# A fused conv-attention and mixture-of-experts block: first layers in fp32 on row halves, routing weights partly by DRAM, products of two experts at a time

### What does this kernel compute?

```python
x = x + conv_ref(ln_over_channels(x), ...)         # x: (4, 64, 16, 16)
t = tokens(x)                                      # (4, 256, 64)
t = t + ffn_ref(layernorm(t), ...)
# conv_ref: 16 of 64 channels: group norm, q, k, v, softmax attention over 256 positions;
#           the other 48 pass; silu; 64x64 projection with batch norm
# ffn_ref, E = 8 experts, 64 -> 128 -> 64:
probs = softmax(xf @ gate_w + gate_b); cw = top 2 of probs, else 0
for e in range(8):
    acc += cw[:, e] * (gelu(xf @ W1[e] + b1[e], approximate=False) @ W2[e] + b2[e])
```

### Which lines change?

- First layers are fp32 products of W1 and TN, one on rows 0 to 63 (image 0) and one on rows 64 to 127 (image 1), two steps at a time over two banks. The splits are gone.
- The residual X and the bias enter elsewhere: SUM starts from X; the projection with its bias b2 (as 16 spare rows of the projection weights against the turned routing weights) is accumulated in bank 3 and joined at the end. For experts 4 to 7 of the second stream the sum is made by products with the identity.
- Routing weights of stream 0, experts 0 to 3, are spread by TensorE as before; all others are stored to DRAM (16 rows) and read back broadcast over 64 partitions.
- VectorE multiplies two experts in one instruction (128 x 512). b2 is no longer added there.
- The softmax of the gate uses tanh of the Gelu table: exp(x) = (1 + tanh(x/2)) / (1 - tanh(x/2)).
- Scores alternate between the two images; projection weights are prepared on GpSimd; one square, one RD and Y2 move to VectorE; ScalarE's Gelu table is loaded by hand.
- The turning of stream 1's routing weights stands behind second layers 0 and 1.

```diff
             def scores(j):
                 for t in range(NT):
+                    for i in range(PAIR):
+                        mm = nc.tensor.matmul(front(j)[S_BANK[i]][:, t * N:(t + 1) * N],
+                                              Q[rows_of(i), j, t * P:(t + 1) * P], K[rows_of(i), j, :], ...)
...
             def hidden(n):
-                both = XS[:, j, :, :].rearrange("p i n -> p (i n)")
-                nc.tensor.matmul(hidden_bank(n)[:, :], W1H[:, e, :], both, start=True, stop=False)
-                nc.tensor.matmul(hidden_bank(n)[:, :], W1L[:, e, :], both, start=False, stop=True)
+                for m in (n, n + 1):
+                    for i in range(PAIR):
+                        last = nc.tensor.matmul(hidden_out(m)[:, i, :], W1[rows_of(i), STEPS[m][1], :],
+                                                TN[rows_of(i), j, :], start=True, stop=True)
...
+            def gather(n):
+                pe.wait_ge(S["t_ok"], t_done(n))
+                last = nc.tensor.matmul(ACC[1], ident[:, :], T[:, n, :], start=False, stop=(n == ON_PE[-1]), ...)
...
-            each(hidden, 0, 1, 2, 3, 4, 5, 6)
-            by_expert(0)
...
-            each(second, 13, 14, 15)
+            logits(0)
+            each(hidden, 0, 2)
+            logits(1)
+            each(hidden, 4, 6)
+            by_expert(0)
+            hidden(8)
+            plain(0)
+            each(weights, 0, 1)
+            each(second, 0, 1)
+            by_expert(1)
+            each(second, 2, 3, 4, 5, 6, 7)
+            each(hidden, 10, 12, 14)
+            each(second, 8, 9, 10, 11, 12, 13, 14, 15)
+            plain(1)
+            each(gather, *ON_PE)
...
+            # SyncE
+            def spread(j, e, count, ok):
+                for i in range(PAIR):
+                    sp.dma_start(CW[rows_of(i), j, e:e + count, :].rearrange("p e n -> p (e n)"),
+                                 scratch[j, i, e:e + count, :].rearrange("e n -> (e n)").unsqueeze(0).broadcast_to(
+                                     [C, count * N])).then_inc(S[ok], 16)
+            sp.wait_ge(S["row0_ok"], 1)
+            sp.dma_start(scratch[0].rearrange("i e n -> (i e) n"), Y1[rows, 0, :]).then_inc(S["rows0_out"], 16)
+            sp.wait_ge(S["rows0_out"], 16)
+            spread(0, PICKED, 4, "cw0_in")
+            sp.wait_ge(S["rows1_out"], 16)
+            spread(1, 0, 4, "cw03_in")
+            spread(1, 4, 4, "cw47_in")
...
+            # ScalarE
+            nc.scalar.preload_act_table_set("gelu_and_others")
+            half_tanh(0)
+            gelu(0, 1, 2, 3, 4)
+            half_tanh(1)
+            act.wait_ge(S["cwT_mm"], 1)
+            nc.scalar.copy(Y1[rows, 0, :], ROWS[0][rows, 0:N]).then_inc(S["row0_ok"], 1)
+            nc.scalar.copy(cwT[:, :], ROWS[0][0:CR, 0:N]).then_inc(S["hi_ok"], 1)
+            gelu(5)
+            weights_out(0)
+            weights_out(1)
+            gelu(6, 7)
+            act.wait_ge(S["row1_ok"], 1)
+            act.dma_start(scratch[1].rearrange("i e n -> (i e) n"), Y1[rows, 1, :]).then_inc(S["rows1_out"], 16)
+            gelu(8, 9, 10, 11, 12, 13, 14, 15)
...
+            # VectorE
+            def routed(n):
+                ... # waits for y_mm and for cw_act, cw0_in, cw03_in or cw47_in
+                nc.vector.tensor_tensor(T[:, n:n + 2, :].rearrange("p e n -> p (e n)"), bank[Y_AT[n]][:, :],
+                                        CW[:, j, e:e + 2, :].rearrange("p e n -> p (e n)"), ALU.mult)
+            def result(j):
+                nc.vector.scalar_tensor_tensor(OUT[:, j, :], ACC[j], pb[:, :], SUM[:, last, :], ALU.add, ALU.add)
```

More of the change, by code:

```diff
@@ L89, in build @@
         later = sb("later", [P, E, E])
-        CR = PAIR * 2 * E
-        pick = sb("pick", [CR, E, PAIR, C], F32R)
+        RE = PAIR * E
+        CR = 3 * RE
+        rows = slice(2 * RE, 3 * RE)
+        pick = sb("pick", [CR, PICKED, PAIR, C], F32R)
         inv_a = sb("inv_a", [P, 3 * QK + 3])
@@ L154, in build @@
         rank = sb("rank", [P, STREAMS, GR, E])
-        cw = sb("cw", [P, STREAMS, GR, E])
-        cws = sb("cws", [P, STREAMS, NT, CR], F32R)
-        cwT = sb("cwT", [CR, STREAMS, N], F32R)
+        cw = sb("cw", [P, STREAMS, NT, CR // RE, RE])
+        cwT = sb("cwT", [CR, N], F32R)
+        scratch = nc.dram_tensor("cw_rows", (STREAMS, PAIR, E, N), F32)
+        XC = sb("XC", [P, N])
+        half = sb("half", [P, STREAMS, GR, E])
+        below = sb("below", [P, STREAMS, GR, E])
+        above = sb("above", [P, STREAMS, GR, E])
         STEPS = [(j, e) for j in range(STREAMS) for e in range(E)]
@@ L186, in build, with hidden_out, expert_out, t_done @@
         S_BANK = (1, 2)
-        PT_BANK = (3, 1)
+        PT_BANK = (3, 2)
+        RD_BANK = 1
         PT_ON_DVE = (0, 1, 2)
[L189 to L195, removed]
-        top = slice(0, C + QK)
[L198 to L207, removed]
+        CB = [bank[2], bank[4]]
+        ROWS = [bank[2], bank[5]]
+        ACC = [bank[3][:, 0:N], bank[3][:, N:2 * N]]
+        HB = [slice(0, 2), slice(6, 8), slice(4, 6), slice(0, 2), slice(6, 8), slice(0, 2), slice(6, 8), slice(4, 6)]
+        top = slice(0, C + QK)
+        def hidden_out(n):
+            return banks[:, HB[n // 2], n % 2 * N:(n % 2 + 1) * N]
+        Y_AT = {0: 2, 2: 4, 4: 5, 6: 2, 8: 0, 10: 1, 12: 6, 14: 7}
+        PAIRS = list(Y_AT)
+        def expert_out(n):
+            return bank[Y_AT[n // 2 * 2]][:, n % 2 * N:(n % 2 + 1) * N]
+        def t_done(n):
+            return PAIRS.index(n // 2 * 2) + 1
         def weights_of(k):
-            j, e = STEPS[2 * k]
-            return CW[:, j, e:e + 2, :].rearrange("p e n -> p (e n)"), CB[SPREAD.index(k) % 2][:, :]
+            return CW[:, 0, 2 * k:2 * k + 2, :].rearrange("p e n -> p (e n)"), CB[k][:, :]
         def rows_of(i):
@@ L238, in differences, with beaten @@
                                   S[f"diff{j}_ok"], 1)
+        def beaten(engine, ops, j):
+            engine.wait_ge(S[f"diff{j}_ok"], 1)
+            ops.tensor_tensor(beats[:, j, :, :, :], diff[:, j, :, :, :],
+                              later[:, :, :].unsqueeze(1).broadcast_to([P, GR, E, E]),
+                              ALU.is_gt).then_inc(S["beats_ok"], 1)
         @block.sync
@@ L280, in _ @@
                                             [P, len(PROJ) * PAIR, C]), ALU.mult).then_inc(S["proj_ok"], 1)
[L281 to L297, removed]
@@ L300, in _ @@
-            pool.wait_ge(S["xh1_ok"], PAIR)
+            pool.wait_ge(S["proj_ok"], 2)
+            pool.wait_ge(S["w2_in"], 16)
+            nc.gpsimd.tensor_copy(pw_bd[rows, ATT, :, :], W2[rows, E:E + PAIR, :]).then_inc(S["b2_ok"], 1)
+            pool.wait_ge(S["b2_ok"], 1)
             differences(pool, nc.gpsimd, 1)
+            pool.wait_ge(S["hi_ok"], 1)
             pool.wait_ge(S["diff1_ok"], 1)
[L303 to L307, removed]
@@ L308, in _ @@
-            pool.wait_ge(S["xl1_ok"], PAIR)
-            for n in range(ON_POOL):
-                add(pool, nc.gpsimd, n)
-            pool.wait_ge(S["t_ok"], ON_POOL + 2)
-            nc.gpsimd.tensor_tensor(SUM[:, ON_POOL, :], T[:, ON_POOL, :], T[:, ON_POOL + 1, :], ALU.add).then_inc(
-                S["pair_ok"], 1)
+            nc.gpsimd.tensor_tensor(cwT[rows, :], Y1[rows, 0, :], cwT[rows, :].bitcast(F32), ALU.subtract).then_inc(
+                S["lo_ok"], 1)
+            pool.wait_ge(S["lo_ok"], 1)
@@ L316, in _ @@
+            for n in ON_POOL:
+                add(pool, nc.gpsimd, n)
+                if n == 3:
+                    pool.wait_ge(S["sum0_ok"], 4)
+                    pool.wait_ge(S["four_ok"], 1)
+                    nc.gpsimd.tensor_tensor(SUM[:, 4, :], SUM[:, 3, :], half_sum[:, 2, :], ALU.add).then_inc(
+                        S["sum0_ok"], 1)
         @block.scalar
@@ L414, in _, with half_tanh, gelu, weights_out @@
                 nc.scalar.activation(R[:, j, :], LN[:, j, :], ACT.Exp, scale=-0.5).then_inc(S["r2_ok"], 1)
-            act.wait_ge(S["tn_ok"], 1)
-            nc.scalar.copy(XS[rows_of(0), 0, 0, :], TN[rows_of(0), 0, :]).then_inc(S["xh00_ok"], 1)
-            for j in range(STREAMS):
+            nc.scalar.preload_act_table_set("gelu_and_others")
+            def half_tanh(j):
                 act.wait_ge(S["lg_ok"], j + 1)
[L420 to L425, removed]
-                    if after == n:
-                        act.wait_ge(S["cwb_mm"], k + 1)
-                        nc.scalar.copy(*weights_of(k)).then_inc(S["cw_act"], 1)
+                nc.scalar.activation(half[:, j, :, :], lg[:, j, :, :], ACT.Tanh, scale=0.5).then_inc(S["half_tanh"], 1)
+            def gelu(*steps):
+                for n in steps:
+                    act.wait_ge(S["h_mm"], n + 1)
+                    nc.scalar.activation(G[:, n, :].rearrange("p (i t) -> p i t", i=PAIR), hidden_out(n), ACT.Gelu,
+                                         bias=b("b1")[:, STEPS[n][1]:STEPS[n][1] + 1]).then_inc(S["g_ok"], 1)
+            def weights_out(k):
```

(195 more changed lines are left out.)

265 lines of the change are left out of this document (121 added, 144 removed).

### What does the profiler show before the change?

The page is one execution under the profiler, slowest core; times in us unless marked ns, Lnnn a source line. Parts: engine busy times, 40 slices in busy tenths (PEclk is TensorE's granted clock), DMA queues, the critical chain, the costliest instruction groups (busy, mean ns, idle before and its releaser), DMA issues.

```text
span 55.0 us, 890 instructions
## 1 busy us (share of the span) xinstructions
PE 48.5 (88%) x258; PEld 33.0 (60%) x258; DVE 33.7 (61%) x114; ACT 33.8 (61%) x78; POOL 24.4 (44%) x40
## 2 busy tenths in 40 slices
PE   3999959859999999999999999999999999999000
PEld 1996538629599667575797777645543536464000
DVE  3629566899857816930599970989633324349930
ACT  1823896976996073499915998099199671980000
POOL 4695000002689999100056830008764548188400
PEclk9999999999955699999995579999999999999999
DMA  0587610000000000000000000000000000200002
GB/s 0 153 223 260 253 49 0 0 0 0 0 0 6 0 0 0 6 12 0 0 0 0 0 0 0 0 0 0 0 0 12 0 0 0 95 0 0 0 0 95
DMA packets 1156, 1.60 MB, mean 29 GB/s; under 512 B 128, under 2 KB 896, under 8 KB 1152
## 3 DMA queue, kind: packets, MB, share of 16 engines
q1 hardware_dynamic: 1008, 1.43, 8.2%
q10 hardware_dynamic: 144, 0.12, 0.8%
HBM read 1.29 MB, written 0.26 MB: 28 GB/s over the span
## 4 chain that ended last, share of the span: by engine, by line
PE 73%; DVE 11%; ACT 6%; issue 3%; DVEq 0%
PE bank L933 15%; PE bank L894 11%; PE bank L895 8%; PE bank L777 6%; PE bank L922 5%; PE bank L706 4%; PE bank L765 4%; PE bank L714 3%; PE bank L750 2%; ACT L408 2%; PE bank L726 2%; PE bank L834 2%; PE bank L795 2%; ACT SQ L402 2%; DVE Z L569 2%
## 5 line engine op out<-in xcount | busy, mean ns | idle before, releaser
L688 DVE SCALAR_TENSOR_TENSOR T<-bank,PB,CW 128x256 f32<-128x256 f32 x16 | 7.3, 484 | 6.9 <-PE bank L933 5.5
L424 ACT ACTIVATE G<-bank,PB 128x512 f32<-128x512 f32 x16 | 10.2, 695 | 1.6 <-PE bank L895 1.4
L230 POOL TENSOR_TENSOR SUM<-T,SUM 128x256 f32<-128x256 f32 x10 | 7.3, 730 | 4.8 <-DVE T L688 4.2
L933 PE MATMUL bank<-G,W 128*64 128x256 f32 x64 | 8.7, 393 | 0.0
L894 PE MATMUL bank<-XS,W1H 128*128 128x512 f32 x16 | 8.0, 499 | 0.1
L895 PE MATMUL bank<-XS,W1L 128*128 128x512 f32 x16 | 7.1, 445 | 0.0
L428 ACT COPY CW<-bank 128x512 f32<-128x512 f32 x7 | 4.0, 586 | 3.3 <-PE bank L922 3.3
L933 PEld LDWEIGHTS bank<-G,W 128*64 128x64 f32 x64 | 3.8, 136 | 3.4 <-issue 1.4
L894 PEld LDWEIGHTS bank<-XS,W1H 128*128 128x128 f32 x16 | 3.6, 226 | 2.0 <-ACT G L424 0.8
L277 POOL TENSOR_TENSOR pw_bd<-pw,own 128x256 f32<-128x256 f32 x1 | 0.6, 612 | 8.5 <-DVE pwc L540 8.5
L372 ACT ACTIVATE PX<-bank,nmax 128x256 f32<-128x256 f32 x8 | 3.7, 473 | 0.8 <-DVE nmax L551 0.8
(11 more groups left out here) (142 smaller groups left out, 96.9 us busy)
## 6 DMA issues: line engine op xcount, KB each, us to landing
W<-in_w SPq DMA_DIRECT2D x1, 512.0 KB, 5.1
X<-in_x SPq DMA_DIRECT2D x2, 128.0 KB, 2.7
W<-in_w SPq DMA_DIRECT2D x1, 256.0 KB, 5.2
out_y<-SUM SPq DMA_DIRECT2D x2, 128.0 KB, 1.7
PA<-in_pack_a ACTq DMA_DIRECT2D x1, 118.5 KB, 2.9
PB<-in_pack_b SPq DMA_DIRECT2D x1, 118.0 KB, 3.4
```

Of the source, the lines that this page charges most:

```text
L230: ops.tensor_tensor(SUM[:, n, :], T[:, n, :], SUM[:, n - 1, :] if e else XR[:, j, :], ALU.add).then_inc(S[f"sum{j}_ok"], 1)
L424: nc.scalar.activation(G[:, n, :], hidden_bank(n)[:, :], ACT.Gelu, bias=b("b1")[:, e:e + 1]).then_inc(S["g_ok"], 1)
L688: nc.vector.scalar_tensor_tensor(T[:, n, :], YB[n % 3][:, 0:N], b("b2")[:, e:e + 1], CW[:, j, e, :], ALU.add, ALU.mult).then_inc(S["t_ok"], 1)
L933: last = nc.tensor.matmul(YB[n % 3][rows_of(i), 0:N], W2[:, e, :], G[:, n, i * N:(i + 1) * N], start=True, stop=True)
```

### What were the times without the change?

| | us |
|---|---|
| median of three executions (57.2 to 57.43) | 57.24 |
| the profiled execution's own time | 57.12 |
| its span | 55.0 |
| busy: PE, PEld | 48.5, 33.0 |
| busy: DVE, ACT, POOL | 33.7, 33.8, 24.4 |
| last second layer ends on PE (chain of waits) | 51.06 |
| mean granted TensorE clock | 0.938 |

### What was expected?

TensorE was taken to bind the second half: from 25 us, 19.3 of work and 2 of waits end it at about 46.3; result and store 2.6 give a span of 48.9, plus 2.1 outside: 51.0 us, range 48.8 to 54.0.

### What happened to the run time?

Change in run time: -8.5%.

| | before | after |
|---|---|---|
| median time, us | 57.34 (57.2 to 57.58) | 52.93 (52.09 to 53.41) |
| again, on a second chip, us | 57.01 (55.57 to 57.41) | 52.46 (51.52 to 52.73) |
| the profiled execution's time, its span, us | 57.12, 55.0 | 53.03, 51.3 |
| normalised stream 0 (TN) starts, us | 26.69 | 23.26 |
| first layers start, us | 29.15 | 24.41 |

The ratio after to before is 0.915 (interval 0.902 to 0.927), on the second chip 0.933 (0.918 to 0.948). Executions of one kernel differ by the clock granted to TensorE, full (2.4 GHz) or for some microseconds half (1.2 GHz): where it was full throughout, before took 55.5 to 55.7 us and after 51.5 to 52.2; where its mean was 0.92 to 0.94, before took 57.0 to 57.4, and at 0.956 to 0.967 after took 52.7 to 53.4.

A forecast was written before the change was run, and what follows sets the result against it.

The forecast's parts named there:

- TensorE binds the second half: Second half of the kernel: TensorE was said to bind it, from the normalised stream at 26.69 us to the last second layer at 51.06.
- The two products run side by side: First layers: two fp32 products on the two row halves of the array overlap, estimated at 0.43 us a layer.
- 6.9 us for the first layers against 10.1 on the chain: First layers on TensorE: sixteen interleaved layers take 6.9 us, where the chain had 10.1 before the change.
- The front comes 1.5 us forward: Ahead of the normalised stream: interleaved scores, projection weights off VectorE and squares off ScalarE bring it some 1.5 us forward, to about 25.
- The interleaved scores: Ahead of the normalised stream: interleaving the scores was to take about 0.8 us less for each stream.
- TensorE ends at 46.3: TensorE's work from 25 us: 19.3 us of products and adds plus 2 us of waits, ending at about 46.3.
- no term for the late weights: Second stream's weights by DRAM: forecast to land at 43 to 46 us, just where they begin to hold the last products.
- the 48.9 forecast: End of the kernel: result and store take 2.6 us after TensorE's end, to a span of 48.9 us.

### Why was the prediction right, and which steps of it were not?

**The main cause.** The kernel went from about 57.1 to 52.7 us for two reasons. First, the split of the operands ahead of the first layers is gone: with the first layers and their split alone put back the kernel took 54.66 us instead of 52.46, 2.2 us. Second, the part ahead of the experts is shorter, and in the traces it no longer has a stretch at half clock: with the front alone put back the kernel took 54.84, 2.4 us. With both put back it took 57.19, the time of before (57.01). All the rest (weights by DRAM, products of two experts, identity adds, b2 by spare rows, the order of TensorE's work) came out at nothing by the medians. At full clock alone the 3.6 us between 55.6 and 52.0 are 2.3 for the first layers, about 0.7 for the front and about 0.65 for the rest; the last two rest on one execution, of 54.92 us. A likely reason why the rest gives so little is that the weights by DRAM come late: with them there early the changed kernel took 50.08 us, 2.0 us less at full clock and 2.4 by the medians. What they cost in the kernel with both parts put back was not measured.

**"TensorE binds the second half": right.** With both products of each first layer on one half, TensorE got 6.9 us more and the kernel took 57.52 us, at full clock 56.3 against 51.5 to 52.2. About 4.4 of the 6.9 us reached the end; the wait for the late weights hid much of the rest.

**"The two products run side by side": right.** A layer took 0.48 us, on one half alone 0.91. I had read 0.43 from four scores that took 1.24 us instead of four times 0.41. The Trainium skill says the same in "TensorEngine Tiling (Array Packing)", Key Properties: different tiles can load weights and multiply in parallel. The traces agree, with 0.48 against 0.91 us.

**"6.9 us for the first layers against 10.1 on the chain": wrong, on both sides.** They took 7.7 us. And the 10.1 us were not the price of two passes. At full clock and one layer behind another the two passes of 512 columns take 0.46 to 0.48 us, what the two fp32 halves take; that is 7.4 us for sixteen. Another 1.7 us was the clock (granted clock 0.51 from 29.0 to 32.5 us, where each pass took 0.43 us instead of 0.23). The last 1.0 us was the order: five times in the kernel before a first layer follows on a product of another kind, and such a group of one or two layers takes 0.2 us more, though at full clock. Here a single one takes 0.67 us on the chain of before, with a second layer behind it (start us, us):

```profile
40.86 0.43 PE bank L894
41.29 0.24 PE bank L895
41.53 0.58 PE bank L933 x4
```

The changed kernel has longer groups, and its second layers took 7.4 us in all where they had taken 8.1. What the first layers gave is the wait ahead of them, from TN to first layer: 3.0 us in the kernel with the split back, 1.15 without it. (In the kernel before it was 2.5 us, and TensorE filled it with small products until 29.02 us, when the split ended too.) They gave 0.8 us ahead of TN as well: while GpSimd split W1, two instructions of VectorE took 0.86 and 0.94 us instead of 0.35 and 0.42, and TN came 14.0 us after the first scores instead of 13.2.

**"The front comes 1.5 us forward": too small.** TN began at 23.26 instead of 26.69 us, 3.4 earlier. The first scores began at 10.08 instead of 10.49 us, but this 0.4 us is no gain: in the other profiled executions they began at 10.1 and 10.8 us with the old front and at 10.3 to 11.0 with the new. From the first scores to TN it is 13.2 us instead of 16.2, and 13.2 again in the three other traces without the split. The interleaved scores, which I gave 0.8 us a stream, gave 0.1: the first stream's four products took 1.14 us instead of 1.24, since the old order already overlapped in the middle. The gain is elsewhere. The projection's bias and weights left VectorE, and from the first scores to the first exponential it is 2.0 us instead of 2.4. The second stream's scores no longer wait for the centred bias and the gates no longer stand between the exponentials; from the first to the last exponential it is 3.2 instead of 3.9. From there to TN it is 8.05 instead of 9.9. And the clock: TensorE was at half clock from 15.4 to 18.7 us before and at full clock there after. All three profiled kernels with the old front had such a stretch, from 14.2, 15.4 and 16.3 us, none of the five with the new one; but the kernel before also had executions at full clock throughout. With the old first layers in both, and at full clock, the old front cost only 0.4 to 0.9 us more (54.92 against 54.0 and 54.5). How much of the 2.4 us is order and how much is clock stays open: at a mean clock of 0.967 it was 1.1 to 1.6 us. What makes the clock fall there is open too. TensorE had been busy without a gap for 2.2 to 3.7 us. Ahead of that it had waited 0.62 or 0.63 us for VectorE's projection bias (until 12.34 us before), a wait that no trace with the new front has; whether it matters was not tried.

**"TensorE ends at 46.3": the total from TN on came out, by terms that balanced.** From TN to the end of the second layers I had 19.6 us; it was 19.4. The first layers took 7.7 us where I had 6.9, and the small products 3.1 with one projection still to come where I had 2.6 for all. The second layers took 7.4 where I had 8.1, and the waits were 1.1 where I had 2.

**The step that failed: no term for the late weights.** I wrote that they would land at 43 to 46 us, "just where it begins to hold the last products", and put nothing into the sum for it, nor a lower clock behind the wait. They landed at 44.07. TensorE waited 1.65 us and then ran the adds at half clock, 3.67 us instead of 1.89. Where the weights were early, the wait was gone and the adds were at full clock. In the profiled execution the span was 2.4 us longer than the 48.9 forecast: the front gave 1.7 more than I had, and from the end of the second layers to the end it took 8.7 us where I had 4.3, namely 1.65 of waiting, 2.0 of adds at the lower clock and 0.6 of a projection that I had counted earlier. So 51.0 was forecast, 52.9 came, and that it lies in the range is in part luck: two errors went opposite ways.

Why the weights are late: the rows are ready at 33.96 us. The store of 16 KB took 3.44 us; it was issued while the first stream's reads were in flight, which moved data until about 35.2 us. The same store took 1.4 us in the kernel with slower first layers, where it came after them, and 5.2 us beside the 1.5 MB of reads of the kernel with the weights early. The Trainium skill has it in "DMA: Bandwidth & Descriptors", Issuing engines are not separate DMA queues: transfers of different issuing engines run on the same 16 DMA engines and interleave. The runs agree in direction, with 3.44 us on ScalarE's queue against 1.4 us. That interleaving makes up the whole difference is not shown: the DMA engines moved next to nothing in the last 2 us of the store, and with the first layers of before it took 1.7 and 1.8 us, also with about 1 us of the reads left. Behind it the four reads take 6.6 us from the first issue to the last landing. Whether another order of the transfers would win the time back wasn't tried.

### What carries over to other kernels?

Take the rate of a pipelined product from the distance of the starts, at one clock and in one order; busy time and chain share mix clocks and neighbours, and two forms of a product can then differ on paper that are equal on the chip. When a round trip through DRAM is forecast to land within a microsecond or two of where it is needed, give it a term: here it cost 2.0 us at full clock and more where the clock fell behind the wait. If the forecast saving of a large change is made of parts, undo the largest two together: if the old time comes back, the rest is worth nothing on balance, though one part of it may hide what another gives. Look at the trace of an undone part for what it slows elsewhere: while GpSimd split the weights, VectorE's instructions became slower, and TN came 0.8 us later.

### What did the runs show of the hardware?

- Two fp32 products of 256 columns on 64 rows each, on different row halves and in different banks, take 0.48 us together and 0.91 us on one half; two fp32r passes of 512 columns on 128 rows take 0.46 to 0.48. A single pair of such passes between fp32 products of the second layers took 0.67 us, at full clock.
- TensorE's clock fell to half for 3.3 to 3.4 us in most cases and once for 6.8 us (14.2 to 21.0, old front put back), in one kernel in some executions and not in others: before 55.6 us at a mean clock of 1.0, 57.1 at 0.938. A fall came in a stretch that had been busy for 3 us (15.4 us, before) as well as behind an idle 1.65 us (45 us, after); behind an idle 1.29 us (47.7 to 49.0 us, old front put back) none came.
- A store of 16 KB to DRAM took 1.4 us with no read in flight, 1.7 to 3.4 us in five traces where the reads of another engine had 1.0 to 1.3 us left, and 5.2 us beside 1.5 MB of them. Broadcast reads from DRAM, 1 MB in four transfers, moved 192 to 254 GB/s in each microsecond between 38.4 and 43.4 us.
- While GpSimd ran subtractions of 128x256 from SBUF to SBUF (3.42 us for four), VectorE's TENSOR_SCALAR of 80x256 took 0.86 us instead of 0.35 and its SCALAR_TENSOR_TENSOR 0.94 instead of 0.42.
